# Layer norms folded into centred weights in a kernel of eight transformer layers

**Profile.** One profiled execution on the slowest core, in us unless ns is written; L12 is line 12 of the kernel. 1 busy time (PEld: TensorE's weight loads), 2 busy tenths in 40 slices (PEclk: granted clock), 3 DMA queues, 4 the chain that ended last, 5 costly groups with the idle time before them and its releaser, 6 DMA issues.

```text
span 727.2 us, 8236 instructions; the slowest of 8 cores (718.8 to 727.2 us)
## 1 busy us (share of the span) xinstructions
PE 546.2 (75%) x2723; PEld 241.0 (33%) x2723; DVE 556.8 (77%) x1117; ACT 349.0 (48%) x619; POOL 136.7 (19%) x147
## 2 busy tenths in 40 slices
PE   2169698889945797998987759386456999998565
PEld 1112122224322432232433636276323323322225
DVE  6868965868478989686846968997788887772696
ACT  2105564566742265756677223530122577677421
POOL 4700430000130011000004631455210200000112
PEclk9557988999986889999999988568667899999997
DMA  6440052000025000400007000600050032000000
GB/s 135 95 87 2 1 115 61 1 2 1 1 68 137 0 2 34 141 1 2 1 3 232 1 0 1 233 0 1 22 152 2 0 106 70 2 2 0 1 0 30
DMA packets 24426, 31.73 MB, mean 44 GB/s; under 512 B 5664, under 2 KB 20000, under 8 KB 23872
## 3 DMA queue, kind: packets, MB, share of 16 engines
q1 hardware_dynamic: 24384, 31.20, 15.8%
HBM read 20.97 MB, written 10.03 MB: 43 GB/s over the span
## 4 chain that ended last, share of the span: by engine, by line
PE 46%; DVE 31%; issue 8%; ACT 6%; DMA 4%; SPq 3%; POOL 1%; ACTq 0%; DVEq 0%; POOLq 0%
PE ps L440 11%; PE ps_core L417 10%; PE ps L398 9%; DVE nm L627 9%; DVE ps L915 3%; ACT work L519 2%; DVE work L208 2%; DMA parts<-work 2%; PE ps L681 2%; PE ps L371 2%; PE ps L698 2%; DVE work L921 2%; DVE work L992 1%; DVE work L983 1%; PE ps L690 1%
## 5 line engine op out<-in xcount | busy, mean ns | idle before, releaser
L627 DVE TENSOR_REDUCE nm<-ps 128x1 f32<-128x512 f32 x384 | 250.9, 684 | 76.9 <-PE ps L398 74.8
L519 ACT ACTIVATE work<-ps_core 128x512 f32<-128x512 f32 x384 | 215.2, 595 | 116.8 <-PE ps_core L417 115.0
L398 PE MATMUL ps<-K,Q 112*128 112x512 bf16 x384 | 162.6, 427 | 52.0 <-DVE nm L627 32.0
L417 PE MATMUL ps_core<-Q,K 114*128 114x512 bf16 x384 | 150.1, 401 | 18.1 <-ACT work L519 11.3
L440 PE MATMUL ps<-work,vx 128*16 128x512 f32 x768 | 104.5, 616 | 2.1 <-ACT work L519 1.9
L398 PEld LDWEIGHTS ps<-K,Q 112*128 112x128 bf16 x384 | 37.7, 100 | 143.4 <-DVE nm L627 104.7
L198 POOL TENSOR_SCALAR ln_var<-ln_mv 128x4 f32<-128x4 f32 x22 | 4.8, 218 | 390.8 <-DVE ln_mv L190 327.5
L417 PEld LDWEIGHTS ps_core<-Q,K 114*128 114x128 bf16 x384 | 36.4, 99 | 122.0 <-ACT work L519 84.2
L921 DVE TENSOR_TENSOR_SCAN work<-work,ps 128x512 f32<-128x512 f32 x32 | 39.0, 1218 | 0.9
L500 ACT ACTIVATE maxT<-ps 8x512 bf16<-8x512 bf16 x24 | 14.1, 586 | 49.1 <-PE ps L404 49.1
L857 ACT ACTIVATE work<-work,s_A 128x512 f32<-128x512 f32 x32 | 22.3, 719 | 21.4 <-DVE work L921 21.2
(11 more groups left out here) (183 smaller groups left out, 760.7 us busy)
## 6 DMA issues: line engine op xcount, KB each, us to landing
parts<-work SPq DMA_DIRECT2D x12, 384.0 KB, 3.7
work<-c_rows SPq DMA_DIRECT2D x2, 2048.0 KB, 12.6
parts<-work SPq DMA_DIRECT2D x12, 256.0 KB, 3.5
s_csx<-c_rows SPq DMA_DIRECT2D x2, 1536.0 KB, 15.6
Q<-parts SPq DMA_DIRECT2D x24, 96.0 KB, 2.8
K<-parts SPq DMA_DIRECT2D x24, 96.0 KB, 3.1
Q<-parts SPq DMA_DIRECT2D x12, 192.0 KB, 4.0
K<-parts SPq DMA_DIRECT2D x12, 192.0 KB, 4.7
```

Source lines behind the costliest of these rows:

```text
L398: pe.matmul(k.bank(f % 2), k.Q[h // HP][0:PRODUCTS, h % HP, t * P:(t + 1) * P], k.K[0:PRODUCTS, h % HP, :], start=True, stop=True).then_in ...
L417: pe.matmul(k.core_bank(n % CORE_BANKS), k.K[0:ROWS, h % HP, kt * P:(kt + 1) * P], k.Q[h // HP][0:ROWS, h % HP, :], start=True, stop=True) ...
L519: act.activation(k.pr[:, u % PROBS, :], k.core_bank(u % CORE_BANKS), ACT.Exp, scale=SOFTMAX_SCALE)\
L627: dve.tensor_reduce(k.nm[:, t, g, place:place + 1], k.bank(max_bank("scores", n)), AX_X, ALU.max)\
```

**Starting point.**

| what | value |
| --- | --- |
| time, median of 3 runs | 732.94 us (732.93 to 757.25) |
| the profiled execution's own time | 729.12 us |
| span of its slowest core (3) | 727.2 us; the cores lie between 718.8 and 727.2 us |
| busy: PE, DVE, ACT, POOL | 546.2, 556.8, 349.0, 136.7 us |
| chain that ended last | PE 46%, DVE 31%, issue 8%, ACT 6%, DMA 4%, SP's queue 3% |
| 300 to 320 us: PE, DVE, ACT busy; exponentials begun | 18.99, 16.03, 12.65 us; 21 |
| 60 to 80 us: DVE busy | 16.02 us |
| 80 to 100 us: DVE busy | 17.96 us |
| 200 to 220 us: PE, DVE busy; exponentials begun | 10.14, 16.22 us; 6 |
| 220 to 240 us: PE, DVE busy; exponentials begun | 11.67, 17.39 us; 0 |
| 480 to 500 us: PE, DVE busy; exponentials begun | 19.20, 19.60 us; 0 |

**Reference program.**

```python
x = x + attn_a(_layernorm(x))   # per-head rms norm of q, k; rope
x = x + ffn(_layernorm(x))      # h = gelu(x @ ternary(W_fc).T)
                                # out = (layernorm(h) * ln_w + ln_b) @ ternary(W_proj).T ; 512 wide
x = x + attn_b(_layernorm(x))   # with biases
x = x + ffn(_layernorm(x))      # the same weights again
x = x + ssm_scan(_layernorm(x)) # 16 states
x = x + fp4_ffn(_layernorm(x))  # weights and activations rounded to fp4 blocks of 16
x = x + attn_c(_layernorm(x))   # with biases
x = x + fp4_ffn(_layernorm(x))

def _layernorm(x, axis=-1, eps=1e-05):
    m = jnp.mean(x, axis=axis, keepdims=True)
    v = jnp.var(x, axis=axis, keepdims=True)
    return (x - m) / jnp.sqrt(v + eps)
```

**Patch.** In the layers a, f, b, g and c, `x` itself is turned, as soon as it is there. The mean is taken out of the weights, once, at setup (`centring` is the identity less 1/128, and is multiplied into `wqkv` and the ternary `W_fc`). The row's rstd is applied as a scale by the instruction that takes the product out of PSUM. In the ternary layers the second norm goes the same way: `W_proj` is scaled by `ln_w` and its mean row subtracted, what `ln_b` adds is a bias added to `x` on GpSimd, and rstd is applied in the residual. The four chunks turned there are all copied out by ScalarE. The raw fp4 weights lie in `s_csx`, the tiles of the scan's C, are loaded with the other weights, and are rounded in the first attentions' time. The planned times of all streams (`PACE`, `SPARE`, `SKEW`) are set anew.

```diff
+def x_turn(pe, k, i):
+    yield FOLD_TURN
     if i == 0:
         pe.wait_ge(k.pool_setup.sem, IDENT_SET)
-    pe.wait_ge(ready.sem, ready.at(i, 1))
-    for t in range(NT):
-        last = pe.transpose(k.bank(0)[:, t * P:(t + 1) * P], src[:, t, :], k.ident[:, :])
+        if k.bank_free:
+            pe.wait_ge(k.dve_setup.sem, k.bank_free)
+        pe.wait_ge(k.x_loaded, 16)
+    else:
+        pe.wait_ge(k.x_ready.sem, k.x_ready.at(i, 0))
+        if i == LAYERS.index("b") and k.lent_q:
+            pe.wait_ge(k.lent_q.ready, k.lent_q.ready_at)
+    for t in range(NT):
+        last = pe.transpose(k.bank(0)[:, t * P:(t + 1) * P], k.x[:, t, :], k.ident[:, :])
     last.then_inc(k.turned.sem, 1)
...
 def attention_pe(pe, k, l, a):
-    yield from ln_turn(pe, k, a.ln, k.xn, k.xn_ready)
+    yield from x_turn(pe, k, a.ln)
     for t in range(NT):
         yield A_PROJ + A_PROJ_STEP * t
         if t == 0:
             pe.wait_ge(k.turned_out.sem, k.turned_out.at(TURNS[a.ln], 1))
-            pe.wait_ge(a.loaded, a.loads)
...
 def attention_act(act, k, l, a):
-    yield from ln_out(act, k, a.ln)
+    yield from ln_out(act, k, a.ln, FOLD_XNT)
     for t in range(NT):
         if not a.biased:
             yield A_RAW + A_PROJ_STEP * t
+            if t == 0:
+                act.wait_ge(k.ln_ready.sem, k.ln_ready.at(NORMS[a.ln], 1))
             act.wait_ge(k.proj_full.sem, k.proj_full.at(l, t + 1))
-            act.activation(k.qkv[:, t, :], k.bank((t + 1) % BANKS)[:, 0:3 * C], ACT.Copy).then_inc(k.raw_ready.sem, 1)
+            act.activation(k.qkv[:, t, :], k.bank((t + 1) % BANKS)[:, 0:3 * C], ACT.Copy, scale=k.ln_rstd[:, t:t + 1])\
+                .then_inc(k.raw_ready.sem, 1)
...
+def x_bias(pool, k, i, bias):
+    pool.wait_ge(k.stats_ready.sem, k.stats_ready.at(NORMS[i], 1))
+    pool.wait_ge(k.turned.sem, k.turned.at(TURNS[i], 1))
+    pool.tensor_tensor(k.x[:, :, :], k.x[:, :, :], bias[:, :].rearrange("p (a c) -> p a c", a=1)
+                       .broadcast_to((P, NT, C)), ALU.add).then_inc(k.x_biased.sem, 1)
...
 def attention_dve(dve, k, l, a):
     yield from ln_stats(dve, k, a.ln)
-    yield from ln_apply(dve, k, a.ln)
     if a.biased:
         for t in range(NT):
             yield A_RAW + A_PROJ_STEP * t
             if t == 0:
                 dve.wait_ge(a.loaded, a.loads)
+                dve.wait_ge(k.ln_ready.sem, k.ln_ready.at(NORMS[a.ln], 1))
             dve.wait_ge(k.proj_full.sem, k.proj_full.at(l, t + 1))
-            dve.tensor_tensor(k.qkv[:, t, :], k.bank((t + 1) % BANKS)[:, 0:3 * C], a.bqkv[:, :], ALU.add)\
+            dve.scalar_tensor_tensor(out=k.qkv[:, t, :], in0=k.bank((t + 1) % BANKS)[:, 0:3 * C],
+                                     scalar=k.ln_rstd[:, t:t + 1], in1=a.bqkv[:, :], op0=ALU.mult, op1=ALU.add)\
                 .then_inc(k.raw_ready.sem, 1)
...
     for c in range(FC):
         yield F_TURN + F_TURN_STEP * c
         if c == 0:
-            pe.wait_ge(k.gn_ready.sem, k.gn_ready.at(l, 1))
+            pe.wait_ge(k.gelu_done.sem, k.gelu_done.at(l, NT))
         if c >= BANKS:
-            pe.wait_ge(k.hT_ready[0].sem, k.hT_ready[0].at(2 * l, 1))
+            pe.wait_ge(k.hT_ready.sem, k.hT_ready.at(l, c - BANKS + 1))
         for t in range(NT):
-            last = pe.transpose(k.bank(c % BANKS)[:, t * P:(t + 1) * P], k.gn[:, t, c * P:(c + 1) * P], k.ident[:, :])
+            last = pe.transpose(k.bank(c % BANKS)[:, t * P:(t + 1) * P], k.gl[:, t, c * P:(c + 1) * P], k.ident[:, :])
         last.then_inc(k.ch_full.sem, 1)
...
 def ternary_act(act, k, l, f):
-    yield from ln_out(act, k, f.ln[l])
+    yield from ln_out(act, k, f.ln[l], FOLD_XNT)
     yield F_FC + 3 * F_FC_STEP + 0.4
+    act.wait_ge(k.ln_ready.sem, k.ln_ready.at(NORMS[f.ln[l]], 1))
     for t in range(NT):
         act.wait_ge(k.fc_full.sem, k.fc_full.at(l, t + 1))
-        act.activation(k.gl[:, t, :], k.bank((t + 1) % BANKS), ACT.Gelu).then_inc(k.gelu_done.sem, 1)
-    for c in (0, 2):
+        act.activation(k.gl[:, t, :], k.bank((t + 1) % BANKS), ACT.Gelu, scale=k.ln_rstd[:, t:t + 1])\
+            .then_inc(k.gelu_done.sem, 1)
+    for c in range(FC):
         yield F_TURN + 0.8 + F_TURN_STEP * c
-        chunk_affine(act, k, l, f, c)
+        act.wait_ge(k.ch_full.sem, k.ch_full.at(FC * l, c + 1))
+        act.activation(k.f_hT[:, c, :], k.bank(c % BANKS), ACT.Copy).then_inc(k.hT_ready.sem, 1)
...
 def ternary_pool(pool, k, l, f):
     yield from ln_scale(pool, k, f.ln[l])
+    yield F_STATS
+    if l == 0:
+        pool.wait_ge(f.ready, f.ready_at)
+    x_bias(pool, k, f.ln[l], f.bias)
     yield from token_scale(pool, k, NORMS[f.ln[l]] + 1, F_RS)
...
 def ternary_dve(dve, k, l, f):
     yield from ln_stats(dve, k, f.ln[l])
-    yield from ln_apply(dve, k, f.ln[l])
...
-    yield F_GN
-    normalised(dve, k, NORMS[f.ln[l]] + 1, k.gn, lambda t: k.gl[:, t, :]).then_inc(k.gn_ready.sem, 1)
-    for c in (1, 3):
-        yield F_TURN + 0.8 + F_TURN_STEP * c
-        chunk_affine(dve, k, l, f, c)
-    yield from residual(dve, k, f.ln[l], 1, F_RES)
+    yield F_RES
+    dve.wait_ge(k.out_full.sem, k.out_full.at(f.ln[l], 1))
+    dve.wait_ge(k.ln_ready.sem, k.ln_ready.at(NORMS[f.ln[l]] + 1, 1))
+    dve.wait_ge(k.x_biased.sem, k.x_biased.at(f.bias_at[l], 1))
+    for t in range(NT):
+        last = dve.scalar_tensor_tensor(out=k.x[:, t, :], in0=k.bank(1)[:, t * P:(t + 1) * P],
+                                        scalar=k.ln_rstd[:, t:t + 1], in1=k.x[:, t, :], op0=ALU.mult, op1=ALU.add)
+    last.then_inc(k.x_ready.sem, 1)
...
@@ -774,6 +796,8 @@
     yield S_SPLIT + 0.6
     if k.spread_before:
         sp.wait_ge(k.spread_before.sem, k.spread_before.at(0, NS))
+    else:
+        sp.wait_ge(k.fp4.ready, k.fp4.ready_at)
...
-def weights_sp(sp, k, q, w):
-    yield W_LOAD
-    sp.wait_ge(k.x_ready.sem, k.x_ready.at(1, 0))
-    for i, m in enumerate((w["q_gate"], w["q_up"])):
-        for c, (i0, n) in enumerate(IC):
-            sp.dma_start(q.raw[i][0:n, c * C:(c + 1) * C], m[i0:i0 + n, :]).then_inc(q.loaded, 16)
-    sp.dma_start(q.raw[2][:, 0:FI], w["q_down"]).then_inc(q.loaded, 16)
...
 def weights_dve(dve, k, q):
...
+    steps = k.w_step
+    yield W_GRID[0] - 1.0
     for i in range(2):
-        k.q_step.done(dve.memset(q.raw[i][IC[2][1]:P, 2 * C:3 * C], 0.0))
+        steps.done(dve.memset(q.raw[i][IC[2][1]:P, 2 * C:3 * C], 0.0))
     for i, n in enumerate((KI * C, KI * C, FI)):
-        at = W_GRID + W_GRID_LEN * i
+        at = W_GRID[i]
         yield at
         if i == 0:
             dve.wait_ge(q.loaded, q.loads)
...
     yield 3.0
     sp.dma_start(k.batch[1].x[:, :, :], w["x"][1].rearrange("(t p) c -> p t c", p=P)).then_inc(k.batch[1].x_loaded, 16)
+    q = k.fp4
+    for i, m in enumerate((w["q_gate"], w["q_up"])):
+        for c, (i0, n) in enumerate(IC):
+            sp.dma_start(q.raw[i][0:n, c * C:(c + 1) * C], m[i0:i0 + n, :]).then_inc(q.loaded, 16)
+    sp.dma_start(q.raw[2][:, 0:FI], w["q_down"]).then_inc(q.loaded, 16)
...
@@ -1299,11 +1317,58 @@
     act.activation(s.A[:, :], s.A[:, :], ACT.Copy, scale=-1.0).then_inc(s.ready, 1)
+def centred_act(act, k):
+    for n, a in enumerate(k.attn):
+        yield C_AT[n] + 0.8
+        act.wait_ge(k.pe_setup.sem, 1 + n)
+        k.act_setup.done(act.activation(a.wqkv[:, :], centred_bank(k, n)[:, 0:3 * C], ACT.Copy))
+        assert k.act_setup.n == a.centred_at
+    f, bank = k.ffn, k.batch[1].bank
+    yield C_FFN + 1.4
+    act.wait_ge(k.pe_setup.sem, C_FC)
+    act.activation(f.weights[:, 0, :], bank(1), ACT.Copy).then_inc(f.ready, 1)
+    yield C_FFN + 2.0
+    act.wait_ge(k.pe_setup.sem, C_BIAS)
+    act.activation(f.bias[:, :], bank(0)[:, 0:C], ACT.Copy).then_inc(f.ready, 1)
...
 def setup_pe(pe, k):
-    f, banks = k.ffn, k.batch[1].bank
-    yield 24.0
+    f, bank, steps = k.ffn, k.batch[1].bank, k.pe_setup
+    for n, a in enumerate(k.attn):
+        yield C_AT[n]
+        if n == 0:
+            pe.wait_ge(k.dve_setup.sem, CENTRING_SET)
+        pe.wait_ge(a.loaded, a.loads)
+        steps.done(pe.matmul(centred_bank(k, n)[:, 0:3 * C], k.centring[:, :], a.wqkv[:, :], start=True, stop=True))
+    yield C_SUM
     pe.wait_ge(k.dve_setup.sem, F_SUMMED)
-    k.pe_setup.done(pe.matmul(banks(0)[:, 0:2], k.ones[:, :], f.wsum[:, :], start=True, stop=True))
+    steps.done(pe.matmul(bank(0)[:, 0:2], k.ones[:, :], f.wsum[:, :], start=True, stop=True))
+    yield C_FFN
+    pe.wait_ge(k.dve_setup.sem, F_SIGNED)
+    pe.wait_ge(k.act_setup.sem, k.attn[2].centred_at)
+    steps.done(pe.matmul(bank(1), k.centring[:, :], f.weights[:, 0, :], start=True, stop=True))
+    assert steps.n == C_FC
+    yield C_FFN + 0.8
+    pe.wait_ge(k.dve_setup.sem, F_SCALED)
+    for c in range(FC):
+        last = pe.matmul(bank(2)[:, 0:C], k.ones[:, :], f.weights[:, 1, c * C:(c + 1) * C], start=(c == 0),
+                         stop=(c == FC - 1))
+    steps.done(last)
+    assert steps.n == C_MEAN
+    for c in range(FC):
```

(121 more changed lines are left out.)

50 lines of the change are left out of this document (17 added, 33 removed).

**Forecast.** TensorE is full within the attention cores, so time lies in the gaps, where one batch's chain of short steps is exposed. Savings 3 + 7 + 6 + 4 + 4 + 1 = 25 us, less 3, net 22: 711 us, range 698 to 723.

**After the run.** The kernel now needs 1.7% less time.

The changed kernel takes 720.18 us (median of 4 runs, 719.34 to 721.75) against 732.94 us; the ratio is 0.9825, 95% interval 0.9801 to 0.985, about 12.8 us or 1.75% faster. Its profiled execution has a span of 717.0 us on the slowest core and 711.9 to 717.0 us over the eight (718.8 to 727.2 before).

The account below looks back on a forecast made before the run.

Parts of the forecast that it names:

- the sum: Savings over the whole kernel: 3 + 7 + 6 + 4 + 4 + 1 = 25 us, before 3 us given back.
- The gap is where the time was: From batch 1's first attention's end (207 us) to batch 0's second attention's exponentials (253 us): widest gap after the cores begin, before the scan.
- The prices of the parts: In that gap: raw fp4 loads off the chain 3.2 us; quantising (about 12 us) and L208 passes off VectorE, taken as 7 us.
- What the rounding costs where it goes: Quantising lands among the first row maxima, VectorE busy 34 of 40 us; with four-instruction ternary residuals, 3 us given back.
- The shortened norms, 15 us in all: Ten folded norms save some 3 us each, ternary layers more; roughly half hidden under the other batch: 6 + 4 + 4 + 1 us.
- 6 us beside two attentions: Ternary layer beside each of two attentions: 3 us saved each, from shorter norms.
- 4 us around the scan: Around the scan, where VectorE is the limit: shorter norms save 4 us.
- 4 us ahead of attentions: Ahead of the second and third attention: shorter norms save 4 us.
- 1 us at the start: At the kernel's start: shorter norms save 1 us.
- What is given back, 3 us: Quantising among the first row maxima and four instructions per ternary residual cost 3 us, leaving net 22 us.
- The way to the other side: Quantising delays first maxima, centring the first batch, new order adds waits; savings hidden, 735 us; within 2% had chance 0.25.

**Why the prediction was wrong on the size, and where it was right.**

I forecast 711 us, most likely faster by over 2%; 720.18 us lies inside the range of 698 to 723 us, but the gain is 1.75%. The main cause of the measured gain is one gap: between batch 1's first ternary gelu and the exponentials of batch 0's second attention, 33.3 us before and 18.3 us after. Both halves of the change open it: with the fp4 weights' load and rounding moved early in the otherwise unchanged kernel it was 30.4 us, with the norms folded and the fp4 weights late 26.6 us. The main cause of the shortfall is a loss of 9.7 us before the first exponential, of which the sum had nothing. By the milestones of the two profiled executions the change won 24.4 us, where I had summed 25 us, and gave back 14.0 us, where I had 3 us. That the time still fell inside the range owes to the width of the range, not to the 3 us.

- **The gap is where the time was: right.** The sum took 3.2 us for the raw loads off the transfer queue and 7 us of the rounding's 12 us on VectorE. With the fp4 move alone the parts were indeed written 3.1 us sooner (209.1 for 212.3 us). But the kernel took 733.7 us, ratio 1.0002.
- **The prices of the parts: right together, wrong one by one.** The sum prices the loads and the rounding as if what leaves the gap were won. With the move alone the gap shrank by 2.9 us and its start came 3.2 us later. The rounding cost that where it went: the last exponential of batch 1's first attention came at 203.3 for 201.6 us (medians; single cores of the two executions overlap), and the last third of the rounding stood between it and batch 1's ternary norm, 8.6 us for 7.5 us on all eight cores. Batch 1's ternary products stood ahead of the row maxima and waited for the whole norm, so these came 3.7 us later although their parts were written sooner. Planning that layer 4 us later as well brought the first maximum to 222.1 us and still left the exponentials at 252.1 us (before: 251.6) and the ratio at 1.0021. With the folding in place the move was worth much: the folded kernel with its setup in a good place took 0.9891 of the time before with the fp4 weights late and 0.9734 with them early, 1.6% or 11.5 us (7.4 us by the profiled executions), of which up to 2.6 us is a wait that the late version had anew. There the gap shrank by 8.3 us and its start came only 0.8 us later.
- **What the rounding costs where it goes: wrongly placed.** I put it among the first row maxima, at 60 to 100 us. In the changed kernel two thirds of it ran from 116 to 126 us and one third from 212 to 217 us, inside the stretch that it was to leave. It cost little there: behind it VectorE still waited 1.7 us for the product that batch 1's residual takes.
- **The trace agrees with an ordering rule.** The Trainium skill, in "PSUM — Partial Sum Buffer", section "Engine vs sequencer instructions", says that ScalarE, VectorE and GpSimd take their queues strictly first in, first out, and that matmuls run in program order. Both the maxima behind the ternary products (3.7 us later with parts written 3.1 us sooner) and the setup behind the first maximum (10.3 us idle in front of it) are that rule at work.
- **The shortened norms, 15 us in all: about the size of what is seen, in other places.** I priced a folded norm at some 3 us: from the statistics of batch 1's ternary norm to the first gelu it takes 9.3 us before and 6.7 us after. I took 6 us beside two attentions, 4 us around the scan, 4 us ahead of attentions and 1 us at the start. With the norms folded, their setup ahead and the fp4 weights late, the profiled execution won 6.7 us in the gap, 4.0 us from there to the scan and 5.4 us in the scans' stretch, and gave back 3.1 us up to the first exponential and 4.0 us after the third attention's. The time of that kernel is 1.1% or 8.0 us under the kernel before.
- **What is given back, 3 us: the term that was mis-sized.** The front alone cost 9.7 us. I looked for it in the rounding among the first maxima. 6.8 us of it was the setup of the ternary weights: shorter norms in the plan pull batch 0's first maxima from a planned 29.7 to 26.6 us, while the setup keeps its planned 26 to 35 us and has grown by the centring. So it fell behind the first maximum, idled through a 10.3 us wait and then ran among the maxima. Planning it earlier, and nothing else, took 6.8 us out of the way from first maximum to first exponential (25.5 to 18.7 us) and some 6.7 us off the kernel: 715.35 us, ratio 0.9734 (0.9717 to 0.9751) for 0.9825.
- **The other 2.9 us of the front** come before the first maximum. The projection starts 1.2 us later (11.0 for 9.8 us): the turn of x is early now, at 3.95 us, but the weights come through one more product and copy once they have landed. These rows are of the kernel after:

```profile
9.76 1.63 PE ps L1351 x2
11.41 0.50 ACT a_wqkv L1324
```

- Another 0.6 us is a reduction of the ternary setup (L1398) that now stands between the two subtractions ahead of the parts' writes, which start 1.7 us apart and no longer 1.1 us. The remaining 1.1 us stays open; it lies between the last copy of the projection, which ends 1.4 us later than before, and the first of these writes, 2.7 us later.
- **The way to the other side**, that centring and a new order hide the savings, was half right: the order did cost some 6.7 us, but 735 us was far off, since 15.0 us were won in one gap.
- **Given back at the end:** 4.3 us after the third attention's first exponential (161.4 us from there to the end before, 165.6 us after). With the old pace constants in the changed kernel it took 163.0 us, so more than half of this came with the new ones; the rest stays open.
- **Open:** what the new pace constants are worth in all; with the old ones the kernel took 724.84 us, interval of the ratio 0.9827 to 0.9927. Which part of the folding opens the gap (the norm ahead of the first product or the one ahead of the second) was not tried either.

**What to carry to other kernels.**

Work that is moved is not gone: look where it lands, and whether that is on another path into the same product, as here. Where two paths run into one product, taking work off one of them alone can be worth nothing: measure the halves of a change apart and together before either is called useless or good. In a kernel whose streams are merged by planned times, shortening one stage moves it ahead of everything that is planned at fixed times; look at each engine's longest wait for work that was ready and stood behind it. Setup belongs in the first wait for a transfer, here 10 us long.

**What the hardware showed.**

- A scale read per partition costs ScalarE time. The copy of a 128x384 product took 484 ns without and 581 ns with the rstd as scale; the gelu of 128x512 took 597 and 686 ns. The Trainium skill, "ScalarE: Activation LUTs", section "What ACT_TABLE_LOAD costs", says some 93 ns for each such operand; the traces, with 97 and 89 ns, agree.
- The same fold on VectorE, product times rstd plus bias, took 601 ns for 553 (128x384), while the residual in four instructions of 342 ns with rstd takes 1.04 us on the chain where one of 680 ns did before.
- A granted clock of 1.00 early in a view need not be a record. The view of the kernel after prints 1.00 (2.4 GHz) until 20 us, 0.66 from 20 to 25 us and 0.50 (1.2 GHz) from 25 to 30 us; TensorE did nothing from 18 to 30 us. But that core's list of granted clocks in the trace begins only at 18.2 us. The two records of 384 columns that centre a layer's weights took 1.63 us at 9.76 us and 1.49 us at 32.0 us, the latter under 0.50, so the early ones were no faster than that. In the kernel before the list begins at 12.7 us with 1.00, and there the records of the first projection start 0.64 us apart until 12.4 us and 0.33 us apart from 12.9 us. So what ran ahead of the first entry ran at the pace of the lower level. The eight records of that projection, before (core 3) and after (core 2):

```profile
9.66 4.32 PE L371 MATMUL ps<-a_wqkv,work 128*128 128x384 f32 x8 [0.69 <-ACT work L248]
12.05 5.46 PE L388 MATMUL ps<-a_wqkv,work 128*128 128x384 f32 x8 [0.67 <-ACT a_wqkv L1324]
```
